# Two half supers in one visit of TensorE, and 25 instead of 24 tiles of source rows made there in round one

## The edit

TensorE handles two halves per visit: the products of both, then the piece of the previous super, then for each of the two its hidden matmuls (round one) and its tiles of source rows. The scatter of round one is done in one piece for all four blocks, the second pair of blocks in other columns of the same bank. VectorE makes the fans of a visit one visit ahead, between the picks. The one-hots `place` are made by ScalarE in eight steps and one more (Abs, then Relu of 1 - value) instead of by one comparison of VectorE. In round one the last half has 4 tiles made by TensorE and 4 gathered; that fourth tile goes to the PSUM place of the first, as bank 2 holds the hidden values. GpSimd may run 6 halves ahead instead of 4. Loops whose body holds more than one pair of supers get a hint at their back edge.

```diff
+VISITS = HPS // 2
-BY_PE = ((3, 3, 3, 3, 3, 3, 3, 3), (3, 3, 3, 4, 3, 3, 3, 4))
-LEAD = 4
+BY_PE = ((3, 3, 3, 3, 3, 3, 3, 4), (3, 3, 3, 4, 3, 3, 3, 4))
+LEAD = 6
...
+    def place_of(rnd, j):
+        return j if j < 3 or rnd > 0 else 0
...
     def slot_free(rnd, k, j):
-        back = [b for b in range(1, HPS + 1) if BY_PE[rnd][k - b] > j][0]
-        return sum(BY_PE[rnd][:k - back]) + j if k >= back else sum(BY_PE[rnd][:k - back]) - sum(BY_PE[rnd]) + j
+        used = [place_of(rnd, m) for h in range(HPS) for m in range(BY_PE[rnd][h])]
+        n = sum(BY_PE[rnd][:k]) + j
+        back = [b for b in range(1, len(used) + 1) if used[n - b] == used[n]][0]
+        return n - back
...
-            with eng.Fori(0, (PAIRS - first) // many) as j:
+            with nc.Fori(0, (PAIRS - first) // many, engines=bass.OrderedEngineSet([eng.engine]),
+                         hint_back_edge=many > 1) as j:
...
+            def places_far(rnd, s, sup, part):
+                if part == 0:
+                    act.wait_ge(s_slots, 1)
+                    wait_pos(act, s_sc, sup)
+                for b in range(part * BPS, (part + 1) * BPS):
+                    act.activation(place[:, b, :], iota[:], ACT.Abs,
+                                   bias=slot_of[:, bass.ds(s * 2 * BPS + b, 1)]).then_inc(s_place_far, 1)
+            def places(sup):
+                act.wait_ge(s_place_far, 2 * BPS * (sup + 1))
+                act.activation(place[:], place[:], ACT.Relu, bias=1.0, scale=-1.0).then_inc(s_place, 1)
...
# TensorE, the body of a super
-                    for k in range(HPS):
-                        products(sup, buf, k)
-                        if not is_first(i, par):
-                            if k == 0:
-                                pe.wait_ge(s_super, sup)
-                                own_sums(rnd, sup - 1, 1 - buf, 1)
-                                aggregate(sup - 1)
-                            if k == 2:
-                                pe.wait_ge(s_sums, TSETS * sup)
-                                turn(sup - 1)
-                            if k - 4 in range(visits(rnd)):
-                                scatter(rnd, sup - 1, 1 - buf, k - 4)
-                        if k == 6:
+                    for v in range(VISITS):
+                        first, second = 2 * v, 2 * v + 1
+                        products(sup, buf, first)
+                        products(sup, buf, second)
+                        if v == 0 and not is_first(i, par):
+                            pe.wait_ge(s_super, sup)
+                            own_sums(rnd, sup - 1, 1 - buf, 1)
+                            aggregate(sup - 1)
+                        if v == 1 and not is_first(i, par):
+                            pe.wait_ge(s_sums, TSETS * sup)
+                            turn(sup - 1)
+                        if v == 2 and not is_first(i, par):
+                            scatter(rnd, sup - 1, 1 - buf)
+                        if v == 3:
                             if not is_first(i, par):
                                 pe.wait_ge(s_add, sup * BPS)
                             own_sums(rnd, sup, buf, 0)
...
+                        for k in (first, second):
+                            if rnd == 0 and not is_last(i):
+                                hidden(rnd, i + par, 1 - par, sup + 1, k)
+                            if not is_last(i):
+                                gather_rows(rnd, s + 1, k)
...
# VectorE, the body of a super
-            def places(rnd, s):
-                wait_pos(dve, s_sc, scattered(rnd, s, 0) - 1)
-                dve.tensor_tensor(place[:], iota_ps.unsqueeze(1).to_broadcast([P, 2 * BPS, SPAN]),
-                                  slot_of[:, bass.ds(s * 2 * BPS, 2 * BPS)].unsqueeze(2).to_broadcast(
-                                      [P, 2 * BPS, SPAN]),
-                                  ALU.is_equal).then_inc(s_place, 1)
...
+                        if spreads:
+                            spread(*of_fan, (first + 2) % HPS)
+                        if not is_last(i):
+                            if v == 0 and not is_first(i, par):
+                                rows_hot(rnd, s + 1)
+                            pick_rows(rnd, s + 1, first, (0,))
+                        if spreads:
+                            spread(*of_fan, (second + 2) % HPS)
+                            keep_hots((v + 1) % VISITS)
+                        if not is_last(i):
+                            pick_rows(rnd, s + 1, first, (1,))
+                        if v == 0 and not is_first(i, par):
+                            keep_own(rnd, sup - 1, 1 - buf, 1)
+                        if v == 2 and not is_first(i, par):
+                            add_windows(rnd, s - 1, sup - 1)
+                        if not is_last(i):
+                            pick_rows(rnd, s + 1, first, (2, 3))
+                            keep_rows(rnd, s + 1, 1 - buf, first)
+                            pick_rows(rnd, s + 1, second, (0,))
+                        if v + 2 < VISITS:
+                            one_hots(rnd, s, v + 2)
+                        elif not is_last(i):
+                            one_hots(rnd, s + 1, v + 2 - VISITS)
+                        if not is_last(i):
+                            pick_rows(rnd, s + 1, second, (1, 2, 3))
+                            keep_rows(rnd, s + 1, 1 - buf, second)
```

More of the change, by code:

```diff
@@ L274, in side, with ps_window @@
             return slice(lo, lo + rows_of(rnd))
[L276 to L284, removed]
+        def ps_window(rnd, b):
+            lo = 4 * BANK + (TPB * WIN if rnd == 0 and b >= 2 else 0)
+            return ps_all[side(rnd, b), lo:lo + SPAN]
         s_net = sem("s_net")
@@ L338, in gnn_program @@
         s_agg_t = sem("s_agg_t")
+        s_slots = sem("s_slots")
+        s_place_far = sem("s_place_far")
         s_place = sem("s_place")
@@ L726, in emit @@
                     buf, _ = ring(rnd, i, par)
[L727 to L736 removed]
+                    rows_next = (rnd, i + par, 1 - par, 2 * i + par + 1)
@@ new lines, in emit @@
+                    for v in range(VISITS):
+                        first, second = 2 * v, 2 * v + 1
+                        if not is_last(i):
+                            if v == 0:
+                                src_hots(*rows_next, first)
+                            src_hots(*rows_next, second)
+                        if v == 0 and not is_first(i, par):
+                            keep_agg(sup - 1)
+                        keep_products(sup, first)
+                        keep_products(sup, second)
+                        if v == 0 and not is_first(i, par):
+                            places_far(rnd, 2 * i + par - 1, sup - 1, 0)
+                        if v == 1 and not is_first(i, par):
+                            keep_turned(sup - 1, 1 - buf)
+                            places(sup - 1)
@@ L737, in emit @@
                         if rnd == 0 and not is_last(i):
-                            if k == 0:
+                            if v == 0:
                                 wait_pos(act, s_h_out[1 - buf], 16 * (i + par))
[L740 to L744, removed]
+                            relu(sup + 1, 1 - buf, first)
@@ new lines, in emit @@
+                        if not is_last(i):
+                            if v + 1 < VISITS:
+                                src_hots(*rows_next, second + 1)
+                        elif v > 0:
+                            keep_sides(rnd, first)
+                            keep_sides(rnd, second)
+                        if rnd == 0 and not is_last(i):
+                            relu(sup + 1, 1 - buf, second)
+                        if v == 0 and not is_first(i, par):
+                            places_far(rnd, 2 * i + par - 1, sup - 1, 1)
@@ L746, in _ @@
                 for_supers(act, emit)
                 last_buf, _ = ring(rnd, PAIRS, 0)
+                places_far(rnd, NSUP - 1, rnd * NSUP + NSUP - 1, 0)
+                places_far(rnd, NSUP - 1, rnd * NSUP + NSUP - 1, 1)
+                places(rnd * NSUP + NSUP - 1)
                 keep_agg(rnd * NSUP + NSUP - 1)
@@ L846, in turn, with scatter @@
                 last.then_inc(s_turn, 1)
[L848 to L859, removed]
-                last.then_inc(s_sc, 1)
+            def scatter(rnd, sup, buf):
+                pe.wait_ge(s_agg_t, sup + 1)
+                pe.wait_ge(s_sums, TSETS * (sup + 1))
+                pe.wait_ge(s_place, sup + 1)
+                wait_pos(pe, s_add, sup * BPS)
+                for pair in ((0, 1), (2, 3)) if rnd == 0 else (range(BPS),):
+                    for j in range(2):
+                        for b in pair:
+                            last = pe.matmul(ps_window(rnd, b), agg_t[:, buf, 2 * b + j, 0:rows_of(rnd)],
+                                             place[:, 2 * b + j, :], start=(j == 0), stop=(j == 1))
+                last.then_inc(s_sc, 1)
@@ new lines, in general_path @@
```

(105 more changed lines are left out.)

56 lines of the change are left out of this document (7 added, 49 removed).

## What the kernel has to compute

```python
w = relu(edge_attr_13 @ w1 + b1) @ w2 + b2        # [E, 256]
W = w.reshape(E, 16, 16)
inv_deg = 1.0 / maximum(segment_sum(ones(E), dst, N), 1.0)
hx = x
for _ in range(2):
    xj = hx[src]                                   # rows of the sources
    m = einsum('ei,eio->eo', xj, W)
    agg = segment_sum(m, dst, N) * inv_deg[:, None]
    hx = gru_cell(agg, hx, w_ih, w_hh, b_ih, b_hh)
out = layernorm(x + hx)
```

## The kernel as it stood

| | |
|---|---|
| time, median of 3 | 5003.18 us |
| the profiled execution's own time | 5003.48 us |
| its span | 5001.7 us |
| TensorE busy | 4811.9 us (96%) |
| TensorE weight loads busy | 4042.5 us (81%) |
| VectorE busy | 4390.6 us (88%) |
| ScalarE busy | 3319.7 us (66%) |
| GpSimd busy | 3675.7 us (73%) |
| chain that ended last, by engine | PE 79%, POOL 9%, issue 7%, DMA 2%, DVE 2% |
| granted clock of TensorE, mean | 0.986 |

### One profiled run, no edit

One profiled execution on the slowest core, in us unless ns is written; L12 is line 12 of the kernel. 1 busy time (PEld: TensorE's weight loads), 2 busy tenths in 40 slices (PEclk: granted clock), 3 DMA queues, 4 the chain that ended last, 5 costly groups with the idle time before them and its releaser, 6 DMA issues.

```text
span 5001.7 us, 123845 instructions
## 1 busy us (share of the span) xinstructions
PE 4811.9 (96%) x41816; PEld 4042.5 (81%) x41817; DVE 4390.6 (88%) x5948; ACT 3319.7 (66%) x5283; POOL 3675.7 (73%) x3879
## 2 busy tenths in 40 slices
PE   6999999999999999999869999999999999999997
PEld 4788888888888888888648888888888888888885
DVE  8888888888888888888748999999899998999997
ACT  4667676667666667666536776767676676767663
POOL 7677777777777777777757777777777777777773
PEclk9999999999999999999979999999999999999998
DMA  7222222221222221222122122121212212121221
GB/s 166 46 66 46 66 46 66 46 66 46 66 46 66 46 66 47 66 47 66 32 51 55 39 55 54 41 55 40 55 39 55 55 40 55 39 55 42 52 49 17
DMA packets 193555, 269.16 MB, mean 54 GB/s; under 512 B 93505, under 2 KB 161828, under 8 KB 180097
## 3 DMA queue, kind: packets, MB, share of 16 engines
q1 hardware_dynamic: 62385, 223.42, 13.3%
q0 software_dynamic: 123584, 31.88, 8.1%
q10 hardware_dynamic: 7026, 6.21, 0.5%
HBM read 201.29 MB, written 54.94 MB: 51 GB/s over the span
## 4 chain that ended last, share of the span: by engine, by line
PE 79%; POOL 9%; issue 7%; DMA 2%; DVE 2%; DVEq 0%; POOLq 0%; ACT 0%; SPq 0%
PE ps_all L802 51%; PE ps_all L814 9%; POOL xg L607 9%; PE ps_all L804 8%; PE ps_all L837 4%; PE ps_all L789 3%; DMA xg<-in_x,idx 2%; PE ps_all L858 1%; PE ps_all L844 1%; DVE fan L1199 1%; PE ps_all L828 1%; DVE shared L1239 1%; DVE xg L1247 0%; PE ps_all L863 0%; DMA xg<-h_rows,idx 0%
## 5 line engine op out<-in xcount | busy, mean ns | idle before, releaser
L802 PE MATMUL ps_all<-parts,src_hot 128*128 128x448 f32 x14400 | 3444.0, 375 | 12.0 <-DVEq L1119 7.0
L802 PEld LDWEIGHTS ps_all<-parts,src_hot 128*128 128x128 f32 x14400 | 2686.5, 189 | 314.2 <-issue 78.2
L607 POOL DMA_INDIRECT xg<-in_x,idx x1979 | 1879.4, 950 | 612.9 <-issue 574.5
L607 POOL DMA_INDIRECT xg<-h_rows,idx x1883 | 1781.4, 946 | 616.8 <-issue 522.6
L676 ACT ACTIVATE src_hot<-keys,neg_key 128x384 fp32r<-128x384 int16 (+1 forms) x3072 | 1680.7, 619 | 782.5 <-PE ps_all L804 773.4
L1239 DVE TENSOR_TENSOR shared<-ps_all,at_hot 128x448 f32<-128x448 f32 x2400 | 1388.3, 616 | 238.0 <-PE ps_all L804 221.2
L1199 DVE TENSOR_TENSOR fan<-xg,ps_all 128x1280 f32<-128x1280 f32 x784 | 1159.6, 1479 | 187.5 <-DMA xg<-in_x,idx 107.2
L1247 DVE TENSOR_REDUCE xg<-shared 128x48 f32<-128x1344 f32 (+1 forms) x768 | 1237.2, 1611 | 81.1 <-DVE shared L1239 2.4
L680 ACT ACTIVATE src_hot<-src_hot 128x1536 fp32r<-128x1536 f32 (+1 forms) x768 | 1184.8, 1543 | 74.4 <-ACT src_hot L676 8.2
L804 PE MATMUL ps_all<-parts,src_hot 128*128 128x448 f32 x2400 | 877.6, 366 | 0.0
L814 PE MATMUL ps_all<-fan,h_sb 128*32 128x160 f32 x12544 | 592.4, 307 | 106.7 <-DVE fan L1199 90.6
(11 more groups left out here) (135 smaller groups left out, 1253.9 us busy)
## 6 DMA issues: line engine op xcount, KB each, us to landing
keys<-key_d SPq DMA_DIRECT2D x96, 832.0 KB
h_d<-h_sb SPq DMA_DIRECT2D x49, 1056.0 KB
h_sb<-h_d SPq DMA_DIRECT2D x49, 1056.0 KB
xg<-in_x,idx POOLq DMA_INDIRECT x1979, 2.4
xg<-h_rows,idx POOLq DMA_INDIRECT x1883, 2.4
ef<-in_ef_t SPq DMA_DIRECT2D x49, 420.0 KB
acc_all<-agg_t SPq DMA_DIRECT2D x1, 3161.0 KB
idx<-in_src_tiles SPq DMA_DIRECT2D x98, 32.0 KB
```

Of the source, the lines that this page charges most:

```text
L607: pool.indirect_dma_start(out=xg[:, buf, at, 0:C], out_offset=None, in_=rows_of, in_offset=bass.IndirectOffsetOnAxis(ap=idx[:, buf, at:at ...
L802: pe.matmul(ps_g[j], src_hot[k % 2][:, kb, j * P:(j + 1) * P], parts[:, m * WHOLE + kb, :], start=(kb == 0 and m == 0), stop=False)
```

## A guess before measuring

GpSimd's gathers and TensorE were taken to pace the supers almost together, GpSimd ahead in round one and TensorE in round two. Savings of 20 us from round one and 30 us from round two gave 4,953 us, range 4,915 to 4,988.

## On the chip

Run time went up by 4.5%.

The changed kernel takes 5226.88 us (median of 8 runs, 5225.13 to 5237.43) against 5003.05 us before in the same comparison: a ratio of 1.0451, 95% interval 1.044 to 1.0463. It is 224 us slower, where 50 us less was forecast.

The account below looks back on a forecast made before the run.

Parts of the forecast that it names:

- VectorE's term: On VectorE in each super: it loses the 1.35 us place operation and gains a pick, with no cost in the sum.
- saving of 2.2 us: TensorE in round two: without the hidden matmul the second half loses both gaps, 0.31 + 0.25 us, four times per super.
- The way named for the other side: In-order VectorE: a spread awaiting gathered rows delays picks, TensorE stalls 0.3 us per visit, 115 us, 5,068 us; slower: 0.09.
- Round two's gain: Round two: TensorE's need drops to 45.9 us, GpSimd takes over at 47.5 us per super; 0.6 us each, 30 us.
- Round one's gain: Round one: one tile moved from GpSimd to TensorE and fewer gaps give 0.4 us per super, 20 us in 48 supers.
- TensorE's need: Round one, per super: 49.4 us rises to 49.6, as the added tile's 1.40 us outweighs 1.25 us of lost gaps.

## Afterwards

### Why the prediction was wrong

The forecast was 4,953 us, faster by 50, and the measured time 5226.9 us, slower by 224.

**The main cause: VectorE frees TensorE's PSUM places late, mostly because of where its register loads stand.** TensorE makes a tile of source rows into one of three or four PSUM places, and must first wait for VectorE's pick of the tile before it in the same place. Its idle time ahead of these tiles grew from 12.0 to 220.2 us, 195.4 of them until a pick. The change reordered VectorE's stream. The register load and branch of the general path came to stand behind two short operations of 0.28 us, where they had stood behind a reduction of 1.55 us, and VectorE then did nothing for up to 1.69 us. The four window additions, two and two before, came in one row ahead of a pick that TensorE needs, with 0.57 and 0.56 us of load between them. With the one load and its branch moved ahead of the two short operations the kernel took 5124.5 us. With the windows' loads made earlier and TensorE's own load moved as well, it took 5052.5 us: 174 of the 224 us, with the same instructions. With the picks of the fourth visit put ahead of the spreads on top, it took 4993.9 us, level with before. So the rest of the loss, some 53 us, was the order of picks and spreads itself, in the fourth visit alone.

This agrees with the Trainium skill, "Perfetto Trace Analysis", section Sequencer Loop, by which a sequencer pushes an engine's instructions into a queue and runs control instructions itself. By that rule a load behind long queued work should be free and one behind short work not. The trace agrees: 0.24 us of idle time ahead of the spread in the kernel before, 1.69 us in the one after.

**The step that failed** was VectorE's term, which the sum put at nothing: VectorE was said to lose an operation of 1.35 us and to gain a pick. That weighs it by busy time, which did fall, from 4390.6 to 4355.9 us. The sum priced gaps on TensorE alone and had no term for the order in which VectorE serves the PSUM places. At 88% busy before the change, and 94% in round two (467.67 us of 500, from 3,000 to 3,500 us), that engine had little room for idle time ahead of a pick. In round two TensorE's four waits measure 1.51, 1.13, 0.96 and 0.84 us per super, 4.2 us when the usual gap of 0.25 is taken off the second, against a saving of 2.2 us forecast there. The difference, 2.0 us, is close to the 2.25 us by which the super grew (48.40 to 50.65 us).

**The way named for the other side** was near. It said that VectorE works in order and that late picks stall TensorE, for 5,068 us. The place of the harm was right. Its trigger, a spread that waits for gathered rows, was not: after the change no such wait is listed in round one, while there had been 33.9 us of them in 1,000 before. And its price of 0.3 us per visit was too small by a factor of over three in round two.

**Round two's gain** was forecast as 48.1 to 47.5 us per super, where GpSimd's 38 gathers take over. That step held once the stalls were gone: 47.50 us per super with the loads moved and the picks first, 48.40 before, 42 us in 47 supers. The saved gaps are real: TensorE's idle time ahead of the product loads fell from 62.1 to 34.0 us in 1,000 in round one.

**Round one's gain** was forecast as 0.4 us per super, the difference of a need of 49.6 us for TensorE against 50.0 of gathers. With the loads moved and the picks first it is 50.42 us against 50.06, so nothing was gained. TensorE's need was right for a super without extra waits: one of them in that variant takes 49.4 us. But such supers are not all of them; GpSimd waits for TensorE 21.5 us in 600, so TensorE leads and the mean is 50.42. Moving all loads and going back to 24 tiles gives 49.85 us per super, GpSimd's pace, and 5023.2 us in all where 25 tiles took 5052.5. After taking off what the kernel before differed between the two comparisons, the 25th tile costs about 24 us there and brings nothing.

**The start** was left out of the sum. The first aggregate begins at 127.4 us instead of 110.7, and at 123 to 127 us in the variants. TensorE's first visit now needs the fans of two halves, so the gathers of two. That this is the reason is argued and was not tried.

**TensorE's own register load** leaves a gap of 1.09 us where the usual one is 0.25, but it is not a cause by itself. Moved alone, the kernel took 5226.8 us, and the wait ahead of the fourth tile grew from 1.24 to 2.20 us. Moved along with VectorE's load, it took 5135.6 us, no less than the 5124.5 us with VectorE's load alone. It was moved too in the two best variants and was not put back there, so whether it counts once the picks are early is open. Making VectorE's window additions late, instead of their loads early, made it worse, 5321.3 us, since TensorE's next sums wait for those additions.

What stays open is the part of the places on ScalarE and of the greater lead of GpSimd: neither was undone by itself. Neither keeps round two from the pace that was forecast for it. The waits in some supers of round one that bring the best variant to 50.42 us, 0.4 more than before, are not split further.

### What to carry to other kernels

Before work is regrouped on the engine that sets the end, write down the order in which its helper engine frees the buffers, and price each free against the moment it is needed; a sum of busy times doesn't show it. On an engine that others wait for, try a register load or a branch right behind a long operation, rather than behind a short one or between short ones in a row. Here that was worth 174 of 5,227 us on VectorE, and on TensorE nothing. When an operation is moved to relieve one wait, look for the other engine that waits for its end.

### What the runs showed of the hardware that was not expected

- The same register loads cost almost nothing or half a microsecond and more each. On VectorE a load shows as 0.30 + 0.19 us of its queue and, with the branch behind it, as up to 1.69 us of idle time. Four window additions took 2.46 us with their loads between them and 1.62 us with the loads made earlier.
- TensorE's clock fell behind two gaps of 1 to 2 us. In one super of the run with the later window additions, TensorE had gaps of 1.96 and 1.12 us with 32 small matmuls between them, and the six loads behind took 1.99 us instead of 1.10. The windows of that run (busy us of PE, PEld, DVE, ACT, POOL, then the granted clock):

```profile
4024.00:4028.00 4.00, 2.33 (x68) 1.65 (x66) 1.76 (x6) 3.29 (x6) 3.08 (x4) 1.00 0.07 8
4028.00:4034.00 6.00, 4.96 (x28) 4.44 (x18) 4.27 (x6) 1.98 (x3) 4.48 (x6) 0.72 0.10 13
4034.00:4050.00 16.00, 15.55 (x153) 13.81 (x152) 14.71 (x20) 9.56 (x18) 9.98 (x11) 1.00 0.39 129
```

The granted clock, a mean of 0.72 over 6 us, was for part of them at the lower of its two levels, 1.2 instead of 2.4 GHz, and it rose again once the tiles of source rows ran without a gap. The Trainium skill, "TensorE: Matmul & The Clock Gate", part 1 (The HAM clock gate), says that the clock follows how busy the array has been; the trace agrees. The mean clock of that whole run was 0.974, against 0.985 in the changed kernel, so its loss of 94 us is not waiting alone. It is not so in every super: from 3,600 to 4,200 us 63 of the 1,788 loads of L834 took over 250 ns in that run, and none of 1,838 in the changed kernel.
